# Owning 64 of every 128 positions instead of every second block of 128, with 64 columns fewer in the last key block

## The diff under test

A core owns 64 positions of every 128. Slots, cos and sin tables and masks follow that order on the host. Of each pair of slots the key blocks are put together anew when keys and values are stored: block 0 of a pair holds the keys of the first 128 positions, block 1 those of the second 128. The first 64 own queries of the 128 on the diagonal lie ahead of all of block 1, so in a masked step the sums and the weighted values of the second key block start 64 columns later. Scores, exponentials and masking keep their columns. A store of values becomes two of 64 partitions each; a store of keys writes runs of 64 positions (128 bytes) where it wrote 128 (256 bytes).

```diff
             def v_store(u):
                 c, g = UNITS[u]
                 n = unit_no(u)
+                dst = v_hbm[c // 2].rearrange("(k two) (s t) d -> t k two s d", two=2, s=2)[:, 4 * (g // 2):4 * (g // 2) + 4]
                 eng.wait_ge(S["dv_vev"], n + 1)
-                eng.dma_start(v_hbm[c // 2].rearrange("(k two) p t -> p k two t", two=2)[:, 4 * (g // 2):4 * (g // 2) + 4, g % 2, :],
-                              by128(evv[n % 2])).then_inc(v_out[n % 2], 16)
+                for i in range(2):
+                    eng.dma_start(dst[:, :, i, 1 - g % 2, :],
+                                  by128(evv[n % 2])[64 * i:64 * i + 64]).then_inc(v_out[n % 2], 16)
...
+                    dst = kT_hbm[c // 2].rearrange("p (k two s t) -> p (k two) s t", two=2, s=2, t=64)
                     eng.wait_ge(S["dv_krope"], 4 * (n + 1))
-                    eng.dma_start(kT_hbm[c // 2].rearrange("p (k two t) -> p k two t", two=2, t=128)[:, 4 * (g // 2):4 * (g // 2) + 4, g % 2, :],
-                                  by128(evk[n % 2])).then_inc(k_out[n % 2], 16)
+                    eng.dma_start(dst[:, 8 * (g // 2):8 * (g // 2) + 8, 1 - g % 2, :],
+                                  evk[n % 2].rearrange("p (c t) -> p c t", t=64)).then_inc(k_out[n % 2], 16)
...
                 for m in range(2):
                     j = 2 * jp + m
-                    eng.matmul(PS[:, 6 * 512 + ql:7 * 512], ones_t[:], PT[:, j * 512 + ql:(j + 1) * 512],
+
+                    q0 = ql + 64 if masked(g, jp) and m else ql
+                    eng.matmul(PS[:, 6 * 512 + q0:7 * 512], ones_t[:], PT[:, j * 512 + q0:(j + 1) * 512],
                                start=(j == 0), stop=(j == last))
-                    mm = eng.matmul(PS[:, 7 * 512 + ql:8 * 512], kv_v[h // 4 % 2][:, j * 128:(j + 1) * 128],
-                                    PT[:, j * 512 + ql:(j + 1) * 512], start=(j == 0), stop=(j == last))
+                    mm = eng.matmul(PS[:, 7 * 512 + q0:8 * 512], kv_v[h // 4 % 2][:, j * 128:(j + 1) * 128],
+                                    PT[:, j * 512 + q0:(j + 1) * 512], start=(j == 0), stop=(j == last))
...
-    m_even = (np.ones((128, 128)) if rho == 1 else np.zeros((128, 128))).astype(bf)
-    m_diag = np.triu(np.ones((128, 128))).astype(bf)
-    masks_np = np.concatenate([m_even, m_diag], axis=1)
+    pos = slot_pos[0:256]
+    key_pos = [np.concatenate([pos[128 + 64 * i:192 + 64 * i], pos[64 * i:64 * i + 64]]) for i in range(2)]
+    masks_np = np.concatenate([kp[:, None] <= pos[None, 128:256] for kp in key_pos], axis=1).astype(bf)
```

More of the change, by code:

```diff
@@ L389, in _ @@
                 eng.wait_ge(k_out[b], 16 * 16)
-                eng.wait_ge(v_out[b], 16 * 16)
+                eng.wait_ge(v_out[b], 32 * 16)
             eng.dma_start(cq_t, cosq).then_inc(S["cq_in"], 16)
@@ L774, in v_out_of @@
                 if n >= 2:
-                    eng.wait_ge(v_out[n % 2], 16 * (n // 2))
+                    eng.wait_ge(v_out[n % 2], 32 * (n // 2))
                 eng.tensor_copy(evv[n % 2], PSb[:, (6 + n % 2) * 1024:(6 + n % 2) * 1024 + 512]).then_inc(S["dv_vev"], 1)
@@ L938, in make_core_inputs @@
     x = np.asarray(d["L0_attn_x"])
[L939 to L948, removed]
+    half = np.arange(64)
+    order = []
+    for p in range(8):
+        for r in (1 - rho, rho):
+            order += [256 * p + 64 * r + half, 256 * p + 128 + 64 * r + half]
+    slot_pos = np.concatenate(order)
+    xs = x[bi][slot_pos]
+    own_idx = np.concatenate([np.arange(s * 128, s * 128 + 128) for s in range(1, 16, 2)])
     own_rows = slot_pos[own_idx]
```

## What the kernel has to compute

```python
xn = layernorm(x)                                   # 4 x 2048 x 4096
q, k, v = rope(xn @ Wq), rope(xn @ Wk), xn @ Wv     # 32, 8, 8 heads of 128
scores = q k^T / sqrt(128);  scores[key > query] = -max
s = (softmax(scores) @ v) @ Wo
g = silu(xn @ w_gate.T * s_gate) * (xn @ w_up.T * s_up)
g = g @ w_down.T * s_down
out = x + s * silu(g)
```

## The kernel as it stood

| what | us |
|---|---|
| three timed executions | 5105.24, 5777.07, 5980.05 |
| the profiled execution, its own time | 5104.48 |
| its span on the slowest core | 5103.0 |
| TensorE busy with matmuls | 4994.8 (98%) |
| VectorE busy | 1720.5 (34%) |
| ScalarE busy | 780.5 (15%) |

### Its profile

The page is one execution under the profiler, slowest core; times in us unless marked ns, Lnnn a source line. Parts: engine busy times, 40 slices in busy tenths (PEclk is TensorE's granted clock), DMA queues, the critical chain, the costliest instruction groups (busy, mean ns, idle before and its releaser), DMA issues.

```text
span 5103.0 us, 59666 instructions; the slowest of 8 cores (5099.0 to 5103.0 us)
## 1 busy us (share of the span) xinstructions
PE 4994.8 (98%) x23747; PEld 2333.5 (46%) x24224; DVE 1720.5 (34%) x2093; ACT 780.5 (15%) x1050; POOL 336.0 (7%) x640
## 2 busy tenths in 40 slices
PE   5899999999999999999999999999999999999999
PEld 3444455555444444444444444444444444444444
DVE  6421355555510034444444444444442000000000
ACT  3200244444400011111111111111110000000000
POOL 1000000000000000000000000000000111111111
PEclk8999999999999999999999999999999999999999
DMA  8533322222155465555555555555557866666665
GB/s 146 82 59 60 64 50 53 56 50 50 34 100 97 93 112 103 93 97 102 97 95 100 102 96 94 102 102 93 98 102 177 185 113 118 107 118 107 112 113 90
DMA packets 187373, 488.07 MB, mean 96 GB/s; under 512 B 66144, under 2 KB 74464, under 8 KB 154848
## 3 DMA queue, kind: packets, MB, share of 16 engines
q0 software_dynamic: 91584, 371.24, 44.9%
q1 hardware_dynamic: 95520, 112.98, 7.2%
HBM read 799.77 MB, written 55.57 MB: 168 GB/s over the span
## 4 chain that ended last, share of the span: by engine, by line
PE 96%; DVE 1%; DMA 1%; issue 1%; ACT 0%; POOL 0%; DVEq 0%; ACTq 0%; POOLq 0%
PE PS L614 40%; PE PS L638 23%; PE PS L499 9%; PE PS L562 8%; PE PS L481 8%; PE PS L539 2%; PE PS L517 2%; PE PS L537 2%; DMA R<-x_seq 1%; DVE stats L741 1%; ACT R L657 0%; DMA WB<-woL 0%; PE PS L464 0%; DVE R L751 0%; PE PS L452 0%
## 5 line engine op out<-in xcount | busy, mean ns | idle before, releaser
L614 PE MATMUL PS<-R 128*128 128x512 bf16 x5801 | 1289.4, 379 | 7.6 <-ACT R L701 1.3
L638 PE MATMUL PS<-R,WB 128*128 128x512 bf16 x5394 | 1182.3, 379 | 5.8
L614 PEld LDWEIGHTS PS<-R 128*128 128x128 bf16 x5920 | 579.2, 98 | 700.0 <-issue 1.8
L638 PEld LDWEIGHTS PS<-R,WB 128*128 128x128 bf16 x5504 | 538.6, 98 | 649.4
L614 PE MATMUL PS<-R,WB 128*128 128x512 bf16 x3638 | 815.5, 379 | 4.8 <-DVE R L865 0.9
L614 PEld LDWEIGHTS PS<-R,WB 128*128 128x128 bf16 x3712 | 363.1, 98 | 439.1 <-issue 1.4
L499 PE MATMUL PS<-R,WB 128*128 128x512 bf16 x1914 | 478.5, 379 | 3.7
L481 PE MATMUL PS<-R,WB 128*128 128x512 bf16 x2000 | 446.0, 381 | 9.2 <-ACT R L657 6.9
L562 PE MATMUL PS<-R,WB 128*128 128x512 bf16 x2006 | 441.6, 379 | 4.6 <-DVE R L810 1.4
L929 DVE TENSOR_TENSOR PS<-PS,WB 128x1024 f32<-128x1024 f32 x32 | 39.4, 1233 | 1107.6 <-ACT PS L732 1101.5
L688 ACT ACTIVATE R<-PS 128x1024 bf16<-128x1024 f32 (+3 forms) x384 | 311.5, 811 | 447.5 <-PE PS L517 447.5
(11 more groups left out here) (86 smaller groups left out, 2557.1 us busy)
## 6 DMA issues: line engine op xcount, KB each, us to landing
WB<-wdL POOLq DMA_DIRECT2D x256, 256.0 KB, 4.6
WB<-wgL POOLq DMA_DIRECT2D x58, 1024.0 KB, 13.9
WB<-wuL POOLq DMA_DIRECT2D x58, 1024.0 KB, 11.0
WB<-woL POOLq DMA_DIRECT2D x32, 1024.0 KB, 10.3
WB<-wqL POOLq DMA_DIRECT2D x31, 1024.0 KB, 9.1
R<-wgL POOLq DMA_DIRECT2D x28, 1024.0 KB, 15.6
R<-wuL POOLq DMA_DIRECT2D x28, 1024.0 KB, 12.8
h_hbm<-R SPq DMA_DIRECT2D x84, 256.0 KB, 2.5
```

Of the source, the lines that this page charges most:

```text
L614: mm = eng.matmul(bank(m_bank(k, m)), w_sum(k, m)[:, d * 128:(d + 1) * 128], XS[m][:, d, :], start=(d == 0 and m not in (6, 7)), stop=(d = ...
L638: mm = eng.matmul(bank(DOWN_BANK[hc % 4] + half), wdb[n % WD_SLOTS][:, k * 128:(k + 1) * 128], h_place(i)[:, half * 512:(half + 1) * 512], ...
```

## Measured

The kernel needs nearly the same time, 0.27% less.

The kernel with the change takes 5092.38 us (median of 11 executions) against 5106.35 us before (median of 11), 14.0 us less. The ratio is 0.9973, with a 95% interval from 0.9963 to 0.9983: a gain of 9 to 19 us, clear of noise and far under 2%. Executions such as the 5777.07 and 5980.05 us above, in which the cores of a die ran at a lower clock, come with either kernel; the ratio leaves them out, and without them the medians are 5105.24 and 5091.78 us, 13.5 us apart. The prediction was 5093 us.

The account below looks back on a forecast made before the run. TensorE was taken to bound attention and the making of keys and values. From the profiled 5104.5 us, a gain of 11.5 us (between 10.4 and 13.8), with stores hidden, gave 5093 us, expected between 5080 and 5109 us.

Parts of the forecast that it names:

- columns taken from TensorE come off the end nearly one for one: In attention: TensorE, busy 298.37 of 300 us, was held to be the bound, so cut columns shorten the kernel.
- The price of a column: In attention: 64 columns fewer save 27 ns per product, 13.8 us over 512 products.
- The term that was too small: Narrowest masked step: products going from 128 to 64 columns stay near 55 ns, leaving 10.4 us from the other 384.
- the changed stores would hide: Where keys and values are made: stores landing in 2.3 and 2.1 us should hide even if twice as long.
- The feared loss of 74 us: Key stores take twice as long, each of 32 holding TensorE up 2.3 us more: 5167 us; no chance of its own.

## Review

### Why the prediction was right, and which term was too small

The main cause is shown: TensorE runs without a gap through attention, and the change takes 64 columns from each of 512 products there. From its first sum (a product with ones) to its last, attention went from 812.7 to 799.3 us, 13.4 us of the 14.0 us between the medians of 5106.35 and 5092.38 us. With the cut alone, put into the kernel before (where it leaves out weights that the result needs), attention took the same 799.3 us and the kernel 5092.41 us; with the new ownership, masks and stores alone it stayed at 812.7 us and the kernel at 5106.89 us.

- That columns taken from TensorE come off the end nearly one for one was right. The hint was that it was busy for 298.37 of 300 us in attention, and even the missing 1.63 us were only records that the trace of that core lacks: another core of the same kernel has all its records and shows 300.00 of 300 us. All later stages kept their 3699.0 us.
- The price of a column was right. From the spacing of starts with 384 columns (163 ns) and with 128 (55 ns) 64 columns were put at 27 ns; measured are 13.4 us / 512 = 26 ns.
- The term that was too small: the prediction held that the quarter of the products that goes from 128 columns to 64 would "stay near 55 ns" and give "nearly nothing", because each needs a weight load of its own and no row showed a shorter spacing. By that the gain would be 10.4 us; the prediction took 11.5 us, between it and the 13.8 us of the full price. These products start 30 ns apart, and with the cut in them alone attention was 3.3 us shorter, 26 ns for each. With the cut in the other three quarters alone it was 10.1 us shorter. The shortest spacing in a trace was taken for a floor, when it was only the narrowest product that the kernel happened to have. The prediction came out right all the same, since 2 us lie inside its range. That its 5093 us came within 1 us of the measured 5092.38 us owes something to luck: it starts from one execution of 5104.5 us, 1.9 us under the median of 5106.35 us, and this makes up for most of the gain that it left out.
- That the changed stores would hide was right: a store of keys landed in 2.7 us in place of 2.3 (2.2 to 2.8 us in the four kernels with the new stores), half a store of values in the 2.1 us of the whole one, and TensorE was busy for all of the 180 us looked at where they are issued. The feared loss of 74 us, 2.3 us for each of 32 stores, did not come; the new layout alone showed no difference (ratio 0.9993, interval 0.9974 to 1.0011).

The Trainium skill, page "TensorE: Matmul & The Clock Gate", section "Back-to-back issue gap", has for a lone matmul at full clock a gap of N / 2.4 + 2.5 ns for N columns, and about 25 ns as the floor of issue for up to 64. By this formula of the Trainium skill the estimate is 216, 56 and 29 ns for 512, 128 and 64 columns. The starts here agree with the formula, and none comes down to the floor: 216 ns for 512 columns (eight query products in a row take 1.89 us, the last of them 0.38, so (1.89 - 0.38) / 7), 55 for 128, 30 for 64. The same section of the Trainium skill gives some 81 ns for 128 columns and 131 ns for 512 in a stream where each matmul has its own weight load. Here every matmul has one, and the spacing is 55 and 216 ns: by this trace it is the formula for the lone matmul that holds.

### What to carry to other kernels

Where TensorE has no gaps, a causal mask is worth cutting finer than its tile: how positions are shared out between cores decides how many columns of a diagonal tile are all masked, and products down to 64 columns were paid by the column here, two of 64 in a row between wider ones. Price such a cut by the spacing of starts, not by the length that the profile gives for one matmul, and don't take the shortest spacing seen for the shortest there is. A small change within one stage is read between two marks in that stage, which repeat to 0.1 us, while the kernel's time scatters by some us, here with the clock granted ahead of attention.

### What was not expected of the hardware

The weight load didn't limit a product of 64 columns. A load of 128 columns is recorded as 98 ns long, and yet products with weights of their own started 30 ns apart. In the kernel after, the weight loads around the narrowest step start as closely as the products (start, length, instruction of the weight queue):

```profile
1009.22 0.10 PEld L543 LDWEIGHTS PS<-R,ones_t 128*128 128x128 bf16 x1
1009.28 0.10 PEld L545 LDWEIGHTS PS<-R 128*128 128x128 bf16 x1
1009.31 0.13 PEld L521 LDWEIGHTS PS<-R 128*128 128x128 bf16 x2
```

The loads at 1009.28 and 1009.31 us start 30 ns apart. The first is recorded as 0.10 us long, and the last line holds two loads within 0.13 us, so the records of loads overlap: like the length of a matmul, the length of a load is not what one costs in a row of them. At which width the load would begin to bind no run here shows; 64 columns was the narrowest, and no more than two such products stood in a row.
